# Remade engine orders, counted by changes of TensorE tiling, in an eight-core transformer block

## The chip, the cores and the metric

The kernel runs as one program on the 8 cores of a Trainium2 chip, four cores on each of its two dies. Every core has its own engines: PE (TensorE, matrix products), DVE (VectorE), ACT (ScalarE), POOL (GpSimd) and SP (SyncE, which here only issues transfers). The cores do not exchange anything. The metric is the device time of the slowest core, in microseconds (us), as the median of several executions.

## What is computed

For x of shape (4, 1024, 128), normalised along its last axis to xn, the block adds an attention and two feed-forward branches to x. Cut to what matters:

```python
q, k, v = split(xn @ Wqkv)                    # 16 heads of 8
Q, K = rope(q), rope(k)
attn = softmax(where(causal, Q @ K.T / sqrt(8), min))
a = (attn @ V) @ Wproj

mlp = silu(xn @ Wg + bg) * (xn @ Wu + bu) @ Wd + bd

qr = (xn @ Wq).reshape(b, t, 2, 4, 64)
sim = einsum('btphn,hkpn->pbthk', qr, keys)   # two halves, 64 keys each
sx, sy = top_k(sim, 8)                        # of each half
scores = top_k(sx[..., :, None] + sy[..., None, :], 8)   # 8 of 512 experts, per head
w = silu(xn . down_embed[idx]) * softmax(scores)
out = x + a + mlp + sum(w * up_embed[idx])
```

## The kernel before

**Tiling.** Two cores share one of the four sequences: a core owns every second token (512 queries, 4 tiles of 128) and computes keys and values for all 1024. Heads come in four groups of four (0 to 3). In the row dimension of PE the four heads of a group lie in four strips of 32 rows, so products of single heads run in four tiles of 32 rows by 128 columns. Heads 0 and 1 of a group are its half 0, heads 2 and 3 its half 1; the halves use different strips, and different pairs of PSUM banks if the order says so.

**Stages.** (1) x lands in two halves of 512 tokens; each half gets its moments (`st`), 1/sigma on POOL (`rs`), the normalised rows (`xv`), a transposition on PE (`xt`) and a copy by ACT (`Xt`). (2) Projections: `qk.0` (queries), `qk.1` and `qk.2` (keys of either half), `vm` (values), `su` and `sm` (router), `gt`, `up` and `dn` (feed-forward and expert input). Keys and queries are rotated (`rp`, `sw`, `rv` on DVE; `rq`, `ra` on POOL for `qk.2`) and split in two parts for precision: `c0` on ACT, and the remainder `v1` on DVE or `w1` on POOL. `sq` lays the parts out by group, and `ea` on ACT copies them to SBUF. (3) First maxima: `mx.h.k` multiplies queries and keys of group h (40 tasks, k from 0 to 9, odd k is half 1), and `mr.h.k` on DVE takes the row maxima from PSUM. After the tenth of a group, `ng` (DVE), `mt` (PE), `Mt` (ACT) and `lo` (DVE) put the negated maxima in two parts, and SP's transfers `nr.h.0` and `nr.h.1` write them into two rows of the queries of that group. (4) `sc.h.m.half` computes scores less maxima (40 tasks), `ex` on ACT takes the exponential, `pv.h.m` multiplies with the values, in tiles of 128 rows by 32 columns, and adds into `ybank`. (5) Beside it the router: the 8 best (`tp`, `cd`, `bs`), 512 sums per head (`ss` on POOL), their exponentials (`we` on ACT), those kept (`kp` on DVE), the sum over heads (`hs` on POOL). (6) Tail: `ct` transposes the experts' weights and `ge` (DVE) multiplies them in, `sl`, `yl`, `ye` and `yd` normalise the attention, `ac` adds all branches in one bank, `Ot` (DVE) adds the residual, SP stores.

**What sets the order.** The order of every engine is a list written out: `PE_ORDER`, `ACT_ORDER`, `DVE_ORDER`, `POOL_ORDER`, `SP_ORDER`. A word such as `mx.0.5@45` is a task and, for PE, the PSUM banks that it writes. `BEFORE` derives from the banks which task of DVE or ACT must have emptied them (`EMPTIED_BY`: `mr` for `mx`, `ex` for `sc`, `Sg` for `gt`, and so on). Every engine runs its list strictly in order, waiting on semaphores; nothing is reordered at run time.

**Tile configurations.** PE works in one of four shapes: the whole 128 by 128 array (projections, transposes, `sq`, `ac`, zero products), two tiles of 64 rows (`su`), four of 32 rows (`mx`, `sc`), or four of 32 columns (`pv`). Read along `PE_ORDER`, the shape changes 86 times in the kernel before.

**Zero products.** `wu.0`, `wu.1` and `wu.2` are `WARM_UP` = 25, 4 and 3 products of zeros; `fl` is one product of zeros that is added to (or stands ahead of) the sums in `ybank`. None of them changes a result.

The lines that the rest needs, beside those below (line numbers are the profile's): `WARM_UP` is line 67, `NUP` (two buffers for `up`) line 68.

Of the kernel before, what the change touches and what calls it, by code (L numbers as in the profile page):

```python
# [114 lines left out]
mx.0.5@45 mx.0.3@23 sq.0.1@1 sm.2@6 mx.0.6@45 mx.0.7@01 sq.2.0@3 sq.0.2@6 sq.1.1@4 mx.0.8@23 mx.0.1@01 dn.2@5 up.0@6
mx.0.4@45 mx.0.9@23 mx.0.0@01 sm.3@6 sq.1.2@5 dn.1@4 dn.3@3 vm.1@2 mx.1.7@01 mx.0.2@45 dn.0@6 sq.2.1@2 gt.2@5 mt.0@3
mx.1.3@01 sq.1.3@6 mx.1.1@45 mx.1.6@01 sq.2.2@2 sq.2.3@3 mx.1.0@45 up.1@6 mx.1.8@01 mx.1.5@23 sc.0.1.0@45 up.2@6
sc.0.0.0@45 mx.1.9@23 fl.0 fl.1 mx.1.2@01 sc.0.0.1@45 sq.0.3@6 sc.0.2.1@23 mx.1.4@45 sc.0.1.1@01 pv.0.0 mx.2.8@01
mx.2.3@45 up.3@6 sc.0.2.0@23 mx.3.2@01 mt.1@6 pv.0.1 sc.0.3.0@45 mx.2.4@23 sc.0.4.1@01 wu.2@6 sc.0.3.1@45 fl.6
mx.2.9@01 mx.2.5@23 sc.0.4.0@45 fl.4 fl.3 pv.0.2 mx.2.7@01 sc.1.0.0@45 pv.0.3 sc.1.0.1@23 mx.2.0@45 sc.1.1.1@01  # L120
ac.0@6 mx.2.2@23 mx.2.6@45 sc.1.2.1@01 fl.5 pv.0.4 sc.1.1.0@01 mx.2.1@23 pv.1.0 sc.1.3.0@45 sc.1.3.1@01 mx.3.0@23
fl.7 mt.2@5 ac.1 sc.1.2.0@01 mx.3.6@23 sc.1.4.1@45 fl.2 pv.1.1 sc.1.4.0@01 mx.3.5@45 pv.1.2 mx.3.3@23 sc.2.0.0@01
sc.2.1.0@45 pv.1.3 sc.2.1.1@23 mx.3.7@01 pv.1.4 mx.3.4@45 sc.2.0.1@01 sl.0.1@2 sl.0.0@3 mx.3.9@45 sc.2.2.0@01 pv.2.0
# [8 lines left out]
ea.0.2 ea.1.1 Sd.2 ui.0 ea.1.2 Sm.3 Sd.1 Vm.1 Sd.3 Sd.0 ea.2.1 Sg.2 Mt.0 be.0 ea.1.3 ea.2.2 be.2 ea.2.3 ln.0 ui.1
ex.0.1.0 be.1 ui.2 ex.0.0.0 we.0.0 ex.0.0.1 ea.0.3 ex.0.1.1 ex.0.2.1 be.3 ln.2 we.0.1 ui.3 ex.0.2.0 Mt.1 ln.1 we.0.2
ex.0.3.0 ex.0.4.1 ex.0.3.1 we.0.3 ex.0.4.0 we.1.0 ex.1.0.0 ex.1.0.1 ex.1.1.1 we.1.1 ln.3 ex.1.2.1 we.1.2 ex.1.1.0
we.1.3 ex.1.3.0 ex.1.3.1 Mt.2 we.2.0 ex.1.2.0 ex.1.4.1 we.2.1 ex.1.4.0 we.2.2 ex.2.0.0 ex.2.1.0 ex.2.1.1 Yc.0.1
# [1090 lines left out]
```

## Time and profile before

| | us |
|---|---|
| median of 3 runs (lowest to highest) | 117.51 (117.21 to 117.75) |
| the profiled execution, its own time | 117.37 |
| its span on the slowest core, core 6 | 115.6 |
| spans of the eight cores | 114.6 to 115.6 |
| PE busy | 109.0 (94%) |
| DVE busy | 92.5 (80%) |
| ACT busy | 79.6 (69%) |
| POOL busy | 62.8 (54%) |

The span runs from the first to the last instruction of the core; 1.8 us of the profiled execution's time lie around it. PE's busy time counts every product from its start to its modelled end, so products that overlap are counted once, and a busy engine is not one at its peak. The names in the rows are those of the program's buffers: `banks` and `ybank` are PSUM, `pmax` the maxima, `neg` their negated parts, `parts` the two-part queries and keys, `wsum` the experts' weights.

### The profile page before, as it was taken

Reading aid. Unit: us, or ns where it says so; the run is one execution under the profiler, and the core shown is the slowest. Engines: PE = TensorE matmul, PEld = TensorE weight load, DVE = VectorE, ACT = ScalarE, POOL = GpSimd, SP = SyncE. Lnnn points to the kernel's source line nnn. Section 1 sums busy time; section 2 is a strip of 40 time slices with the busy share of each in tenths; the row PEclk is TensorE's granted clock in tenths of the full one; section 3 lists DMA queues with packets and bytes.
Section 4 is the critical chain, followed back from the end, with each engine's and each line's share of the span. In section 5 each row is a group of like instructions: output and inputs, shape, how many; then the busy total and the mean of one; then the engine's idle time right before and its main releaser. Section 6 shows DMA issues by size and latency. Waiting matters only on the chain.

```text
span 115.6 us, 3064 instructions; the slowest of 8 cores (114.6 to 115.6 us)
## 1 busy us (share of the span) xinstructions
PE 109.0 (94%) x1258; PEld 64.4 (56%) x1258; DVE 92.5 (80%) x186; ACT 79.6 (69%) x132; POOL 62.8 (54%) x94
## 2 busy tenths in 40 slices
...
DVE  5665988999999879899999999998899998023321
...
PEclk9999999999999999999999999999999999999999
...
DMA packets 2494, 4.69 MB, mean 41 GB/s; under 512 B 432, under 2 KB 1072, under 8 KB 2480
## 3 DMA queue, kind: packets, MB, share of 16 engines
...
q10 hardware_dynamic: 416, 0.66, 2.7%
...
q14 instruction: 4, 0.03, 0.1%
...
## 4 chain that ended last, share of the span: by engine, by line
PE 80%; DVE 10%; DMA 5%; ACT 1%; issue 1%; SPq 0%
PE ybank L1081 15%; PE banks L1050 10%; PE banks L1014 9%; PE banks L999 9%; PE banks L1116 8%; DMA pT<-in_x 5%; PE banks L1032 4%; DVE parts L832 3%; PE banks L951 3%; PE banks L1061 3%; PE banks L976 3%; PE banks L955 2%; DVE pmax L844 2%; PE banks L953 2%; PE banks L1097 2%; PE ybank L932 2%
## 5 line engine op out<-in xcount | busy, mean ns | idle before, releaser
L844 DVE TENSOR_REDUCE pmax<-banks 128x2 f32<-128x1024 f32 (+1 forms) x40 | 47.7, 1219 | 4.1 <-PE banks L1032 2.0
L697 ACT ACTIVATE pT<-banks 128x896 f32<-128x896 f32 (+1 forms) x40 | 36.0, 936 | 5.3 <-PE banks L1061 5.0
L574 POOL TENSOR_TENSOR ssum<-sim 128x512 f32<-128x512 f32 x16 | 18.5, 1161 | 11.4 <-DVE wsum L879 11.4
L1081 PE MATMUL ybank<-pT,vaug 128*32 128x512 f32 (+7 forms) x256 | 19.8, 413 | 0.0
L1014 PE MATMUL banks<-ks,qs 24*128 24x512 f32 (+2 forms) x96 | 17.6, 435 | 0.2 <-DVE pmax L844 0.2
L1050 PE MATMUL banks<-qs,ks 26*128 26x64 f32 (+7 forms) x128 | 17.4, 353 | 0.0
L879 DVE SCALAR_TENSOR_TENSOR wsum<-ssum,best,wsum 128x512 f32<-128x512 f32 x16 | 16.4, 1035 | 0.0
L1050 PEld LDWEIGHTS banks<-qs,ks 26*128 26x128 f32 x128 | 9.7, 182 | 8.5 <-ACT pT L697 4.0
L1014 PEld LDWEIGHTS banks<-ks,qs 32*128 32x128 f32 (+1 forms) x96 | 7.7, 182 | 8.3 <-issue 3.4
L999 PE MATMUL banks<-xnT,ffn_in 128*128 128x512 f32 x24 | 12.3, 614 | 0.0
L740 ACT ACTIVATE wsum<-ssum,wbias 128x512 f32<-128x512 f32 x16 | 11.5, 719 | 1.0 <-POOL ssum L574 0.9
L587 POOL TENSOR_TENSOR coef<-coef,wsum 128x512 f32<-128x512 f32 x8 | 11.1, 1390 | 0.2
L921 PE MATMUL banks<-zero_cols 128*128 128x512 bf16 x32 | 9.0, 440 | 1.2 <-DVE zero_cols L779 1.2
L1081 PEld LDWEIGHTS ybank<-pT,vaug 128*32 128x32 f32 x256 | 6.4, 109 | 5.4 <-issue 3.1
L1061 PE MATMUL banks<-masks 32*128 32x32 bf16 x128 | 9.4, 176 | 0.0
L1061 PE MATMUL banks<-masks,mask_moved 32*128 32x32 bf16 x128 | 9.1, 176 | 0.0
L893 DVE TENSOR_TENSOR gT<-banks,gT 128x512 f32<-128x512 f32 x4 | 2.7, 689 | 7.2 <-PE banks L1097 7.2
L532 POOL TENSOR_TENSOR hT<-hT,xn 128x512 f32<-128x512 f32 x4 | 5.1, 1271 | 5.4 <-ACT xn L757 5.4
L1032 PE MATMUL banks<-masks,steps_ident 32*128 32x64 bf16 x256 | 7.9, 190 | 0.0
L653 ACT ACTIVATE ks<-banks 128x512 fp32r<-128x512 f32 x8 | 4.8, 596 | 4.4 <-PE banks L955 4.2
L1032 PEld LDWEIGHTS banks<-masks,steps_ident 32*128 32x128 bf16 x256 | 5.0, 93 | 2.8 <-issue 2.2
L1061 PEld LDWEIGHTS banks<-masks 32*128 32x128 bf16 x128 | 5.6, 93 | 1.5 <-issue 0.2
(115 smaller groups left out, 181.5 us busy)
## 6 DMA issues: line engine op xcount, KB each, us to landing
...
pT<-in_x SPq DMA_DIRECT2D x2, 256.0 KB, 4.5
...
res<-in_own SPq DMA_DIRECT2D x1, 256.0 KB, 9.6
out<-res SPq DMA_DIRECT2D x1, 256.0 KB, 2.0
```

Of the source, the lines that this page charges most:

```text
L574: g.tensor_tensor(ssum[:, m % NSS, :, :], s[:, h, 0:XI].unsqueeze(2).to_broadcast([P, XI, NKEYS]), s[:, RH + h:RH + h + 1, :].to_broadcast ...
L587: g.tensor_tensor(dst, dst, wsum[:, m % NWS, :], ALU.add).then_inc(out_sem, 1)
L697: a_.activation(pT[:, q % NPT, heads[0]:heads[-1] + 1, 0:cols.shape[2]], cols, ACT.Exp, scale=SCALE)\
L740: a_.activation(wsum[:, m % NWS, :], ssum[:, m % NSS, :, :].rearrange("p x y -> p (x y)"), ACT.Exp, bias=wbias[:, i, h:h + 1]).then_inc(ou ...
L844: v.tensor_reduce(dst, pair(("mx", h, k)).rearrange("p b (s w) -> p b s w", w=wd), axis=AX.X, op=ALU.max).then_inc(out_sem, 1)
L879: v.scalar_tensor_tensor(out=wt, in0=ssum[:, m % NSS, :, :].rearrange("p x y -> p (x y)"), scalar=best[:, i, h, KPH - 1:KPH], in1=wt, op0= ...
L999: t_.matmul(by_block(single(task)), ffn_in[:, a, f * P:(f + 1) * P], xnT_own, start=True, stop=True)\
L1014: ins = t_.matmul(bank[:, slot, at:at + wd], qs[r, h, i * P:(i + 1) * P], ks[r, h, k0:k0 + wd], start=at == 0, stop=False, skip_group_chec ...
L1032: ins = t_.matmul(cols, steps_ident[r, 96 - ROWS * q:96 + P - ROWS * q], seen[:, :, ROWS * own:ROWS * (own + 1)], start=False, stop=True, ...
L1050: ins = t_.matmul(bank[:, slot, at:at + TQ - OWN * kt], ks[r, gr, kt * P:(kt + 1) * P], qs[r, gr, OWN * kt:TQ], start=at == 0, stop=False, ...
L1061: ins = t_.matmul(bank[:, slot, at + ROWS * part:at + ROWS * (part + 1)], rows[r, :], ident_own[r, r], start=False, stop=True, skip_group_ ...
L1081: ins = t_.matmul(ybank[VS * j:VS * (j + 1), q0:TQ], vaug[:, kt, v0:v0 + VS], pT[:, q % NPT, j, at:at + TQ - q0], start=task == PV_FIRST[s ...
```

## The change

All five lists are replaced, and with them the banks of PE's tasks. The set of tasks is the same but for `wu.1`, which is gone (its four zero products stood between the two transpositions `xt.0` and `xt.1`), and `wu.0` has 20 products in place of 25. One wait is written differently, since the order of `ui` and of `hu` may now differ.

```diff
-WARM_UP = (25, 4, 3)
+WARM_UP = (20, 4, 3)
...
 PE_ORDER = """
-wu.0@1 xt.0@3 wu.1@5 qk.1@3 xt.1@6 qk.0@4 su@01 qk.2@6 sm.0@3 sm.1@2 vm.0@4 gt.3@3 sq.1.0@6 sq.0.0@1 gt.1@2 gt.0@0
...
 ACT_ORDER = """
-ld.5 ld.3 sb Xt.0 pk Xt.1 pq Su qc.2 c0.1 Sm.0 c0.0 Vm.0 Sm.1 ea.1.0 ea.0.0 Sg.3 Sg.1 Sg.0 c0.2 ea.0.1 Sm.2 ea.2.0
...
+ld.5 ld.3 Xt.0 pk sb Xt.1 Su pq qc.2 c0.1 Vm.0 Sm.0 Sg.0 c0.0 ea.1.0 Sd.0 Sm.1 ea.0.0 c0.2 Sd.1 Sd.2 Sm.3 ea.2.0
+ea.2.1 be.0 ea.1.1 ln.0 ea.0.1 Vm.1 we.0.0 we.0.1 we.0.2 Sm.2 ea.2.2 Sg.1 Sd.3 ea.0.2 Sg.2 Sg.3 Mt.0 ea.2.3 be.1
...
 DVE_ORDER = """
-z0 vy st.0 st.1 xv.0 xv.1 rp.1 sw.1 rv.1 rp.0 sw.0 rv.0 v1.1 v1.0 tp.0 sw.2 tp.1 bs.0 mr.0.5 mr.0.3 mr.0.6 mr.0.7
...
+z0 vy st.0 xv.0 st.1 xv.1 rp.1 sw.1 rv.1 rp.0 sw.0 v1.1 rv.0 tp.0 v1.0 sw.2 tp.1 mr.0.7 bs.0 mr.0.6 bs.1 mr.0.5 mr.0.8
+mr.0.3 zs.0 mr.0.0 mr.0.4 mr.0.1 mr.1.6 mr.1.8 mr.0.9 mr.0.2 tp.2 kp.0.0 ng.0 mr.1.5 mr.1.0 mr.1.3 mr.1.7 lo.0 tp.3
...
 SP_ORDER = """
-ld.0 ld.1 ld.2 ld.6 ld.4 ld.9 lm ld.7 ld.8 ld.10 ld.11 nr.0.0 nr.0.1 nr.1.1 nr.1.0 nr.2.1 nr.2.0 nr.3.0 nr.3.1 so
+ld.0 ld.1 ld.2 ld.6 ld.4 ld.9 lm ld.7 ld.8 ld.10 ld.11 nr.0.1 nr.0.0 nr.1.0 nr.1.1 nr.2.1 nr.2.0 nr.3.0 nr.3.1 so
...
+UPS = [t[1] for t in ACT_TASKS if t[0] == "ui"]
...
                     m = rank("ui", f)
                     if m > NUP:
-                        w.wait_ge(done["hu"], m - NUP)
+                        w.wait_ge(done["hu"], rank("hu", UPS[m - 1 - NUP]))
```

What the lists say, counted. Changes of tile configuration on PE: 86 before, 74 now; 19 of them ahead of the first scores (`sc.0.1.0`) in both. Places where a `mx` without mask products (k from 4 to 7) is directly followed by a four-tile task of the other half: 10 before, 7 now, of which after the first scores 7 and 5. Value products directly behind another: none before, 4 now. Loads of ACT's function tables: 2 before (at the start, and behind `Mt.0`); now 4 (at the start, ahead of `be.0`, `Sg.1` and `be.1`).

**PE at the start of the program.** `L939` (now `L927`) is a transposition, `L921` (`L909`) a zero product, `L976` (`L964`) is `qk`, `L962` (`L950`) `su`, `L983` (`L971`) `vm`, `L990` (`L978`) `sm`, `L999` (`L987`) one of `gt`, `up` and `dn`. Before:

```order
L921 MATMUL banks<-zero_cols 128x512 x25
L939 MATMUL banks<-consts,xn 128x128 x4
L921 MATMUL banks<-zero_cols 128x512 x4
L976 MATMUL banks<-xnT,wqkv 128x512
L939 MATMUL banks<-consts,xn 128x128 x4
L976 MATMUL banks<-xnT,wqkv 128x512
L962 MATMUL banks<-simw 128x64 x8
L976 MATMUL banks<-xnT,wqkv 128x512
L990 MATMUL banks<-wsim,xoT 128x512 x2
L983 MATMUL banks<-wqkv,xnT 128x128 x4
```

And now:

```order
L909 MATMUL banks<-zero_cols 128x512 x20
L927 MATMUL banks<-consts,xn 128x128 x4
L920 MATMUL ybank<-zero_cols 128x512
L964 MATMUL banks<-xnT,wqkv 128x512
L971 MATMUL banks<-wqkv,xnT 128x128 x4
L927 MATMUL banks<-consts,xn 128x128 x4
L950 MATMUL banks<-simw 128x64 x8
L964 MATMUL banks<-xnT,wqkv 128x512 x2
L978 MATMUL banks<-wsim,xoT 128x512
L987 MATMUL banks<-xnT,ffn_in 128x512 x2
```

The values' projection and one zero product moved ahead of the second transposition, and the queries' projection moved behind it and behind `su`.

**DVE between the maxima of group 0 and their second part.** `L844` (now `L832`) is `mr`, `L861` (`L849`) `tp`, `L867` (`L855`) `bs`, `L879` (now `L867`) `kp`, `L849` (now `L837`) `ng.0`, `L855` (now `L843`) `lo.0`. Before:

```order
L861 MAX top<-sim 128x8 x8
L867 MAX best<-cand 128x8 x4
L844 TENSOR_REDUCE pmax<-banks 128x2
L849 TENSOR_REDUCE nmax<-pmax 128x16
L844 TENSOR_REDUCE pmax<-banks 128x2
L867 MAX best<-cand 128x8 x4
L844 TENSOR_REDUCE pmax<-banks 128x2
L855 TENSOR_TENSOR neg<-banks,neg 16x128
```

And now:

```order
L832 TENSOR_REDUCE pmax<-banks 128x2 x4
L849 MAX top<-sim 128x8 x8
L867 SCALAR_TENSOR_TENSOR wsum,inside<-ssum,best,wsum 128x512
L837 TENSOR_REDUCE nmax<-pmax 128x16
L832 TENSOR_REDUCE pmax<-banks 128x2
L832 TENSOR_REDUCE pmax<-banks 128x2x2
L832 TENSOR_REDUCE pmax<-banks 128x2 x2
L843 TENSOR_TENSOR neg<-banks,neg 16x128
```

Twelve maxima stand ahead of `lo.0` before, sixteen now: two more of group 1 in front of `ng.0`, and four in place of two behind it.

**PE at the end.** `L1081` (now `L1069`) is `pv`, `L1097` (`L1085`) `ct`, `L1089` (`L1077`) `sl`, `L1116` (`L1104`) `ac`. Before, from the last exponentials' products on:

```order
L1081 MATMUL ybank<-pT,vaug 32x320 x4
L1081 MATMUL ybank<-pT,vaug 32x128 x4
L1097 MATMUL banks<-consts,coef 128x128 x4
L1081 MATMUL ybank<-pT,vaug 32x256 x4
L1081 MATMUL ybank<-pT,vaug 32x192 x4
L1097 MATMUL banks<-consts,coef 128x128 x4
L1116 MATMUL banks<-ffn_out,gT 128x128 x4
L1089 MATMUL banks<-ysum,consts 128x256 x2
```

And now:

```order
L1069 MATMUL ybank<-pT,vaug 32x128 x4
L1069 MATMUL ybank<-pT,vaug 32x448 x4
L1085 MATMUL banks<-consts,coef 128x128 x8
L1077 MATMUL banks<-ysum,consts 128x256
L1085 MATMUL banks<-consts,coef 128x128 x4
L1077 MATMUL banks<-ysum,consts 128x256
L1085 MATMUL banks<-consts,coef 128x128 x4
L1104 MATMUL banks<-ffn_out,gT 128x128 x8
```

All four transpositions `ct` now stand behind the last value product; three of them stood among the last value products.

## Rows read from the trace of the kernel before

**Rows 1.** The page: busy time, and the span in 40 slices.

```profile
PE 109.0 (94%) x1258; PEld 64.4 (56%) x1258; DVE 92.5 (80%) x186; ACT 79.6 (69%) x132; POOL 62.8 (54%) x94
...
DVE  5665988999999879899999999998899998023321
...
PEclk9999999999999999999999999999999999999999
```

**Rows 2.** The page: the chain that ended last, shares by engine.

```profile
PE 80%; DVE 10%; DMA 5%; ACT 1%; issue 1%; SPq 0%
```

**Rows 3.** Pieces of that chain in order: start us, us, what.

```profile
39.97 0.86 PE banks L999 x2
...
45.80 1.06 PE banks L999 x2
...
107.04 0.89 PE banks L1116 x8
```

**Rows 4.** Timeline of PE, two stretches: start us, us, engine, line, operation.

```profile
47.14 0.50 PE L1014 MATMUL banks<-ks,qs 24*128 24x512 f32 x2
...
47.26 0.45 PE L1050 MATMUL banks<-qs,ks 26*128 26x448 f32 x2
...
60.86 0.48 PE L1014 MATMUL banks<-ks,qs 24*128 24x512 f32 x2
61.14 0.47 PE L1050 MATMUL banks<-qs,ks 26*128 26x256 f32 x4
```

**Rows 5.** Timeline of the opening, all engines.

```profile
1.19 7.18 PE L921 MATMUL banks<-zero_cols 128*128 128x512 bf16 x25 [1.19 <-DVE zero_cols L779]
...
5.87 1.04 POOL L459 TENSOR_TENSOR rstd<-vareps,half_neg 128x4 f32<-128x4 f32 x1 [0.20 <-DVE vareps L794]
...
8.03 2.37 DVE L799 TENSOR_SCALAR xn<-pT,meanvar,rstd 128x128 f32<-128x128 f32 x8
...
12.78 1.12 PE L976 MATMUL banks<-xnT,wqkv 128*128 128x512 f32 x2 [0.69 <-ACT xnT L661]
...
16.41 0.69 DVE L828 TENSOR_TENSOR pT<-pT,yinv 128x512 f32<-128x512 f32 x1
...
16.54 0.60 ACT L673 ACTIVATE qk_row<-banks 128x512 f32<-128x512 f32 x1 [0.46 <-PE banks L976]
...
17.21 2.35 POOL L466 TENSOR_TENSOR pT<-qk_row,pT 128x1024 f32<-128x1024 f32 x1 [1.86 <-ACT qk_row L673]
...
17.68 3.88 DVE L832 TENSOR_TENSOR parts<-pT,parts 128x512 fp32r<-128x512 f32 x2 [0.58 <-ACT parts L677]
...
21.62 0.50 PE L955 MATMUL banks<-parts,sel 128*128 128x512 f32 x1 [0.48 <-DVE parts L832]
...
24.47 4.74 DVE L844 TENSOR_REDUCE pmax<-banks 128x2 f32<-128x1024 f32 x4
```

**Rows 6.** Timeline of DVE: around `lo.0`, and one `kp`.

```profile
41.75 1.23 DVE L844 TENSOR_REDUCE pmax<-banks 128x2 f32<-128x1024 f32 x1 [0.59 <-PE banks L1032]
42.89 0.27 DVE L855 TENSOR_TENSOR neg<-banks,neg 16x128 fp32r<-16x128 f32 x1
...
85.94 0.74 DVE L879 SCALAR_TENSOR_TENSOR wsum<-ssum,best,wsum 128x512 f32<-128x512 f32 x1
```

**Rows 7.** Issues on SP of group 3's maxima, and a landing of the page (KB, us).

```profile
91.02 1.09 SPq L421 DMA_DIRECT2D qs<-neg  x2
...
out<-res SPq DMA_DIRECT2D x1, 256.0 KB, 2.0
```

**Rows 8.** Timeline of ACT: the table load in the middle, and the last exponential.

```profile
41.72 1.28 ACT L605 ACT_TABLE_LOAD   x1
...
104.12 0.92 ACT L697 ACTIVATE pT<-banks 128x896 f32<-128x896 f32 x1 [0.70 <-PE banks L1061]
```

**Rows 9.** Timeline of PE, the last stretch.

```profile
106.39 0.66 PE L1097 MATMUL banks<-consts,coef 128*128 128x128 f32 x4
...
111.31 1.06 PE L1116 MATMUL banks<-ffn_out,gT 128*128 128x128 f32 x8
```

More of the change, by code:

```diff
@@ L113 @@
 PE_ORDER = """
-wu.0@1 xt.0@3 wu.1@5 qk.1@3 xt.1@6 qk.0@4 su@01 qk.2@6 sm.0@3 sm.1@2 vm.0@4 gt.3@3 sq.1.0@6 sq.0.0@1 gt.1@2 gt.0@0
[L115 to L123, printed above, removed]
@@ L128 @@
 """
 ACT_ORDER = """
-ld.5 ld.3 sb Xt.0 pk Xt.1 pq Su qc.2 c0.1 Sm.0 c0.0 Vm.0 Sm.1 ea.1.0 ea.0.0 Sg.3 Sg.1 Sg.0 c0.2 ea.0.1 Sm.2 ea.2.0
[L132 to L135, printed above, removed]
@@ new lines @@
+ea.1.2 ea.1.3 ui.0 ex.0.1.0 ui.1 ex.0.0.1 ea.0.3 ex.0.0.0 we.0.3 ui.2 ex.0.2.0 ln.1 ex.0.1.1 Mt.1 ex.0.2.1 be.3 be.2
+we.1.0 ex.0.3.0 we.1.1 ex.0.3.1 ex.0.4.0 ex.0.4.1 we.1.2 ln.2 ui.3 ex.1.0.1 we.1.3 ex.1.0.0 ex.1.2.0 ex.1.1.1 ex.1.2.1
+ex.1.1.0 ex.1.3.1 Mt.2 we.2.0 we.2.1 ex.1.4.0 ex.1.4.1 ln.3 ex.1.3.0 ex.2.0.0 ex.2.1.0 we.2.2 ex.2.1.1 Yc.0.1 Yc.0.0
+ex.2.0.1 yl.0.0 ye.0.0 yl.0.1 ex.2.4.0 we.2.3 we.3.0 ex.2.4.1 ex.2.3.0 Mt.3 ye.0.1 we.3.1 ex.2.2.1 ex.2.2.0 ex.2.3.1
+ex.3.2.0 we.3.2 ex.3.2.1 ex.3.0.0 ex.3.0.1 ex.3.3.1 ex.3.3.0 ex.3.4.0 we.3.3 ex.3.4.1 ex.3.1.1 ex.3.1.0 Yc.1.0 Yc.1.1
@@ L139 @@
+yl.1.0 yl.1.1 ye.1.0 ye.1.1
 """
 DVE_ORDER = """
-z0 vy st.0 st.1 xv.0 xv.1 rp.1 sw.1 rv.1 rp.0 sw.0 rv.0 v1.1 v1.0 tp.0 sw.2 tp.1 bs.0 mr.0.5 mr.0.3 mr.0.6 mr.0.7
-tp.2 mr.0.8 mr.0.1 mr.0.4 bs.1 mr.0.9 mr.0.0 tp.3 bs.2 mr.0.2 ng.0 mr.1.7 bs.3 mr.1.3 lo.0 mr.1.1 mr.1.6 zs.0 mr.1.0
-zs.2 mr.1.5 mr.1.8 mr.1.9 mr.1.2 kp.0.0 mr.1.4 zs.1 ng.1 mr.2.8 mr.2.3 zs.3 mr.3.2 lo.1 kp.0.1 mr.2.4 kp.0.2 mr.2.9
-mr.2.5 mr.2.7 kp.0.3 mr.2.0 kp.1.0 mr.2.2 mr.2.6 mr.2.1 kp.1.1 ng.2 mr.3.0 ci.0 lo.2 kp.1.2 kp.1.3 mr.3.6 mr.3.5
@@ L146 @@
-mr.3.3 kp.2.0 ci.1 mr.3.7 mr.3.4 kp.2.1 mr.3.9 kp.2.2 mr.3.1 mr.3.8 ng.3 kp.2.3 yd.0.1 ci.2 lo.3 kp.3.0 kp.3.1
-yd.0.0 kp.3.2 kp.3.3 ci.3 ge.0 ge.2 ge.3 ge.1 yd.1.1 yd.1.0 Ot
+z0 vy st.0 xv.0 st.1 xv.1 rp.1 sw.1 rv.1 rp.0 sw.0 v1.1 rv.0 tp.0 v1.0 sw.2 tp.1 mr.0.7 bs.0 mr.0.6 bs.1 mr.0.5 mr.0.8
+mr.0.3 zs.0 mr.0.0 mr.0.4 mr.0.1 mr.1.6 mr.1.8 mr.0.9 mr.0.2 tp.2 kp.0.0 ng.0 mr.1.5 mr.1.0 mr.1.3 mr.1.7 lo.0 tp.3
+mr.1.4 kp.0.1 mr.1.1 mr.1.9 mr.1.2 bs.3 ng.1 mr.2.9 zs.1 mr.2.8 kp.0.2 kp.0.3 bs.2 mr.3.2 lo.1 mr.2.3 kp.1.0 mr.2.0
```

19 lines of the change are left out of this document (8 added, 11 removed).

## The prediction

> **What bounds the kernel now.** I read the page first: PE is busy for 94% of the span, DVE for 80%, and DVE's slices stand at 8 or 9, with one 7, from the fifth to the thirty-third [rows 1]. So there are two engines near their limit, and DVE has nothing to spare while the maxima run. The chain that ended last is PE for 80% and DVE for 10% [rows 2]. I then went along PE's timeline. From 12.78, where `qk.0` begins [rows 5], to the end of its last product at 112.37 [rows 9], PE is almost never without work: what I find as waiting is 0.75 at `sq.0.0`, held by DVE's remainder `v1.0` [rows 5], and some 0.6 in small pieces behind the first scores, half of it where the chain leaves PE for DVE near 66. A change pays only if it takes work off PE, or time off what PE waits for.
>
> **What the change takes off PE.** A change of tile configuration has its price in the rows. A feed-forward product between two tasks of the same shape takes 0.86 from start to next start, one between two changes 1.06; with two products of 128 by 512 in each [rows 3]. So one change costs 0.10. An output sum with no change beside it takes 0.89 [rows 3]. Twelve fewer make -1.2, all behind the first scores. Some of it is handed back: a `mx` without masks that is followed by the other half costs almost nothing (its product at 47.14 and the scores at 47.26 run side by side, 0.12 apart), and followed or preceded by its own half about 0.3 (60.86 to 61.14, 0.28) [rows 4]. Behind the first scores there are two such places fewer, +0.6. Two zero additions (0.23 each, 512 columns at full clock; the 25 of `wu.0` give the rate, below) now stand ahead of the first scores, -0.46, and one up product (0.86) has moved behind them, +0.86; one hidden `mx` moved ahead, -0.05. From the first scores to the end of PE the kernel before takes 112.37 - 47.26 = 65.1 [rows 4, 9]. The new order has 65.1 - 1.2 + 0.6 - 0.46 + 0.86 - 0.05 = 64.85 there, -0.25.
>
> The four products of `wu.1` and five of `wu.0` cost nothing on the path: `wu.0` ends at 8.37 and PE then waits for x [rows 5], and `wu.1` filled a wait for the copy `Xt.0`. Taking them out gives nothing; what they may have covered is the clock (a rival below).
>
> **The opening.** DVE now normalises the first 512 tokens before it looks at the rest. 1/sigma is ready at 6.91 [rows 5], so `xv.0` begins at 7.0 in place of 8.03 and `xt.0` at 8.1, a good microsecond earlier; the second half's moments (1.5: eight short operations and a sum) end at 9.55, 1/sigma (1.04 on POOL) at 10.7, `xv.1` (1.1) at 11.85, against 10.40 before. PE fills this with `qk.1` and `vm.0`, then `xt.1` from 11.9, `su` (1.53) to 13.9, and `qk.0` starts at 13.9, 1.1 later than before [rows 5]. `qk.2` follows, its copy on ACT begins at 15.95 in place of 16.54 [rows 5], and POOL's rotation of it, 2.35 long, runs from 16.6 to 18.95. On DVE `rp.0` waits for `qk.0`: 15.1 to 16.4, `sw.0` to 17.1, and then comes `v1.1`, which again stands under POOL's rotation. Before, the two remainders took 3.88 together, where an operation of the same size with POOL idle (`rv.0`) took 0.69 [rows 5]; the first ended half a microsecond behind the rotation. I let `v1.1` end 0.6 behind it, at 19.6, and `v1.0`, which now stands behind `rv.0` and `tp.0`, run free at 21.4 to 22.2. `sw.2` and `tp.1` follow, and the first maximum starts at about 24.15, against 24.47 (with `bs.0` ahead of it) [rows 5]. DVE gains 0.3 at most; PE has spent the same time, and a wait of 0.35 at `sq.1.0` beside some 1.3 at `sq.0.0`.
>
> The Trainium skill (SBUF — State Buffer, section "Who interferes with whom") states that a VectorE instruction with two SBUF inputs contends with a GpSimd one that reads SBUF, under an exclusive lock. By that, `v1.0` runs free as I assumed. Were both remainders stretched to the mean of 1.98 wherever they stand, the first maximum would start a good microsecond later and the sum would be 119.4; the ends of the two remainders speak for the lock.
>
> **DVE up to the first scores.** This is where I expect the change to lose. The scores of group 0 need `lo.0`, and ahead of it DVE now has 16 maxima in place of 12. A maximum takes 1.23, and one follows the other after 1.14 to 1.18 (four in 4.74) [rows 5]. Four more make +4.6; `kp.0.0` (0.74 [rows 6]) and `zs.0` (0.15) are added, `tp.3` (1.1) and, net of `bs.0`, one `bs` (0.4) go behind: +4.0. DVE's own idle time ahead of `lo.0` was 1.3 (0.59, 0.47 and small pieces; the largest stands in [rows 6]); with PE running ahead of it I let 1.0 of that vanish. So `lo.0`, which ended at 43.16 [rows 6], ends at 43.16 - 0.3 + 4.0 - 1.0 = 45.9. The later maxima are not lost, since they need not be done afterwards, but until then PE cannot use its lead: it has three pairs of banks for maxima, and each next task on a pair waits for DVE. Without waits PE's own order would reach the first scores at about 46.6.
>
> SP now issues `nr.0.1` first, which needs `lo.0`, so `nr.0.0`, whose data are ready earlier, queues behind it. Two issues take 1.09 together, so the second starts 0.57 after the first, and the nearest landing is 2.0 after an issue [rows 7] (the landing of these small ones isn't in the trace; it may be shorter, and a bound from below is 1.5). First scores: 45.9 + 0.05 + 0.57 + 2.0 = 48.55, against 47.26 [rows 4]: **+1.3**. Its ends are +0 (DVE drops all idle time and the landing takes 1.5) and +2.
>
> **ACT and the tail.** ACT now loads its table four times, 1.28 each [rows 8]. The loads ahead of `be.0` and `Sg.1` fall where ACT waits for PE. The third stands between `Mt.0` and the copies that `sc.0.1.0`'s bank needs; by rows they end at about 47.8, inside the wait for the landing, so I cost it at nothing, and at 1 us if ACT is late there. The Trainium skill (ScalarE: Activation LUTs, section "What ACT_TABLE_LOAD costs") puts a switch at about 2.66 with a drain of 1.38. That would end the copies at 49.2, and the sum would be 119.0. The row decides: between the operations around it there is 1.3 in all.
>
> Behind `mt.3`, ACT has one more expert exponential and one inverse (1.1 together), and the four `ct` (0.49 each) stand behind the last value product, three of which filled waits before. The last exponential ended at 105.04 [rows 8] and PE 7.33 later; the new order has 0.96 + 4 x 0.49 + 2 x 0.43 + 4 x 0.89 + 2 x 0.45 + 0.17, or 8.4. Against that, `mt.3` stands 1.5 earlier in PE's work. Nothing to 0.8 remains; I take **+0.5**. And the small waits of 0.6 in the rest of the kernel before should go, since PE trails DVE there by more than before: **-0.6**.
>
> **Sum.** +1.3 - 0.25 + 0.5 - 0.6 = +0.95 on the profiled execution's 117.37: 118.3. That execution lies 0.14 under the median of 117.51, so on the median it is +0.8, or 0.7% slower.
>
> **Rivals.** (a) *PE's work decides, 116.2.* If DVE keeps up (the idle time vanishes and the issues land quickly), the first scores come at 46.6, PE's own time: -0.66 in place of +1.3, and with the rest -0.35 and a little of the tail's price the time is 116.2 to 116.4. For it: PE is 80% of the chain [rows 2]. Against it: DVE's slices are full [rows 1] and the count of maxima is not in doubt. It decides if `lo.0` ends before 44.0. (b) *The two cancel, 117.4.* Half of the delay of the first scores is regained, by shorter landings or because the product behind them find PE less held by banks. Nothing in the rows excludes it. (c) *The clock falls, 120.0.* PE now has only the transposition, one zero addition and part of `qk.1` between 7.3 and 10.3. At the start of the span 25 zero products took 7.18 [rows 5], the first at 0.43 a piece and the later at 0.22: two levels, 1.2 and 2.4 GHz. If an idle opening takes PE back to the lower level for as long as the first eight products had it (8 x 0.43 = 3.4), half of that in work is lost, 1.7: 118.3 + 1.7. The page's PEclk row stands at 9 throughout [rows 1], also where PE paused before (8.37 to 9.19), but no pause there is as long as the new one. (d) *The changes of configuration aren't saved*, because waits on banks hide them anyway: the 1.2 is missing, 119.5. (e) *A table switch stops ACT for twice its row*, and the one ahead of `be.1` delays the bank of the first scores: 0.7 more, 119.0.
>
> **Chances.** Forecast 0.40, (a) 0.24, (b) 0.20, (c) 0.07, (d) 0.06, (e) 0.03. A measurement of this kernel tells about 0.5% from no change. The forecast's own spread puts a good part below 118.1, so: slower by over 0.5%: 0.47; within 0.5%: 0.28; faster: 0.25. The range reaches down to (a) and up to (d): 116.1 to 119.7.
>
> **What would show it.** In the new trace: whole-array products between equal shapes at 0.86 and between changes at 1.06, with 74 changes (right if PE's total busy time falls by 2 us or more); the first DVE maximum at 24 to 24.5; `lo.0` ending at 45.5 to 46.3; the first score product (L1038) at 48 to 49, with a wait ahead of it; PE from there to its end 64.5 to 65.5; PEclk at 9 in all slices behind the first. The forecast is wrong if the first scores start before 47.3, or if DVE idles over 2 us between its first maximum and `lo.0`.

## The result: 1.5% faster where 0.7% slower was forecast

The changed kernel takes **115.76 us** (median of 4 runs, 115.54 to 115.98); the kernel before took 117.59 beside it (117.21 to 117.75). The ratio is 0.9849, with a 95% interval of 0.9813 to 0.9884. The forecast was 118.3, its range 116.1 to 119.7. The profiled execution took 115.97; its slowest core is core 7, with a span of 114.1 (112.8 to 114.1 on the eight). Medians, here and below, are over all executions of a run; ratios leave out a kernel's slow ones, in which cores showed a lower granted clock than in its others.

### The profile page after: what moved, and what is told of

Its sections match the earlier page's. It is cut to its first block, busy times and chain, and to the rows that moved or that the text cites. A ratio compares the mean times of both kernels' runs of the same rounds, so it can differ in the third digit from the quotient of the medians.

```text
span 114.1 us, 3046 instructions; the slowest of 8 cores (112.8 to 114.1 us)
## 1 busy us (share of the span) xinstructions
PE 106.9 (94%) x1249; PEld 63.9 (56%) x1249; DVE 86.3 (76%) x186; ACT 81.1 (71%) x134; POOL 62.2 (55%) x94
## 4 chain that ended last, share of the span: by engine, by line
PE 74%; DVE 11%; POOL 5%; DMA 4%; issue 2%; ACT 1%
PE ybank L1069 16%; PE banks L1002 11%; PE banks L1038 8%; PE banks L1104 8%; PE banks L987 6%; DMA pT<-in_x 4%; PE banks L1020 4%; PE banks L1049 3%; PE banks L939 3%; PE banks L943 2%; DVE parts L820 2%; PE banks L941 2%; POOL rstd L447 2%; PE ybank L920 2%; DVE xn L787 2%
## 5 line engine op out<-in xcount | busy, mean ns | idle before, releaser
L832 DVE TENSOR_REDUCE pmax<-banks 128x2 f32<-128x1024 f32 (+1 forms) x40 | 47.6, 1217 | 4.3 <-PE banks L1020 3.2
L1069 PE MATMUL ybank<-pT,vaug 128*32 128x512 f32 (+7 forms) x256 | 19.1, 412 | 0.0
L1002 PE MATMUL banks<-ks,qs 24*128 24x512 f32 (+2 forms) x96 | 18.7, 438 | 0.4 <-DVE pmax L832 0.3
L867 DVE SCALAR_TENSOR_TENSOR wsum<-ssum,best,wsum 128x512 f32<-128x512 f32 x16 | 12.3, 776 | 6.8 <-ACT wsum L728 6.8
L1038 PE MATMUL banks<-qs,ks 26*128 26x64 f32 (+7 forms) x128 | 16.7, 354 | 0.0
L987 PE MATMUL banks<-xnT,ffn_in 128*128 128x512 f32 x24 | 12.5, 623 | 0.0
L575 POOL TENSOR_TENSOR coef<-coef,wsum 128x512 f32<-128x512 f32 x8 | 10.1, 1273 | 1.2 <-DVE wsum L867 1.1
L1069 PEld LDWEIGHTS ybank<-pT,vaug 128*32 128x32 f32 x256 | 7.1, 109 | 4.9 <-issue 1.6
L909 PE MATMUL banks<-zero_cols 128*128 128x512 bf16 x23 | 7.8, 511 | 1.2 <-DVE zero_cols L767 1.2
L649 ACT ACTIVATE xnT<-banks 128x512 f32<-128x512 f32 x2 | 1.2, 602 | 7.6 <-PE banks L927 7.6
L987 PEld LDWEIGHTS banks<-xnT,ffn_in 128*128 128x128 f32 x24 | 4.0, 189 | 3.7 <-issue 2.4
L943 PE MATMUL banks<-parts,sel 128*128 128x512 f32 x12 | 5.0, 421 | 0.8 <-DVE parts L820 0.7
```

The source lines that it names most:

```text
L575: g.tensor_tensor(dst, dst, wsum[:, m % NWS, :], ALU.add).then_inc(out_sem, 1)
L832: v.tensor_reduce(dst, pair(("mx", h, k)).rearrange("p b (s w) -> p b s w", w=wd), axis=AX.X, op=ALU.max).then_inc(out_sem, 1)
L867: v.scalar_tensor_tensor(out=wt, in0=ssum[:, m % NSS, :, :].rearrange("p x y -> p (x y)"), scalar=best[:, i, h, KPH - 1:KPH], in1=wt, op0= ...
L987: t_.matmul(by_block(single(task)), ffn_in[:, a, f * P:(f + 1) * P], xnT_own, start=True, stop=True)\
L1002: ins = t_.matmul(bank[:, slot, at:at + wd], qs[r, h, i * P:(i + 1) * P], ks[r, h, k0:k0 + wd], start=at == 0, stop=False, skip_group_chec ...
L1038: ins = t_.matmul(bank[:, slot, at:at + TQ - OWN * kt], ks[r, gr, kt * P:(kt + 1) * P], qs[r, gr, OWN * kt:TQ], start=at == 0, stop=False, ...
```

## The profile after

The page of the changed kernel, against [rows 1, 2]: busy time, two rows of the 40 slices, and the chain by engine.

```profile
PE 106.9 (94%) x1249; PEld 63.9 (56%) x1249; DVE 86.3 (76%) x186; ACT 81.1 (71%) x134; POOL 62.2 (55%) x94
...
DVE  5355979998999999999999798998969642034711
...
PEclk9999999999999999999999999999999999999999
...
PE 74%; DVE 11%; POOL 5%; DMA 4%; issue 2%; ACT 1%
```

PE is 2.1 less busy, DVE 6.2. The clock is full, and PE still holds most of the chain. Pieces of that chain (start, us, what), against [rows 3]:

```profile
49.83 1.06 PE banks L987 x2
...
87.90 0.89 PE banks L1104 x8
```

The unit prices on the whole-array side are the old ones: 1.06 for a feed-forward product between two changes of shape, 0.89 for an output sum with none beside it.

The opening and the way to the first scores, in the timelines of PE, DVE and ACT on core 7 (start us, us, engine, line, operation), against [rows 4 to 6, 8]:

```profile
8.95 0.63 PE L927 MATMUL banks<-consts,xn 128*128 128x128 f32 x4 [0.77 <-PE banks L909]
...
17.88 2.44 DVE L820 TENSOR_TENSOR parts<-pT,parts 128x512 fp32r<-128x512 f32 x1
...
21.88 0.67 DVE L820 TENSOR_TENSOR parts<-pT,parts 128x512 fp32r<-128x512 f32 x1
...
24.45 1.23 DVE L832 TENSOR_REDUCE pmax<-banks 128x2 f32<-128x1024 f32 x1 [0.24 <-PE banks L1002]
...
46.17 1.28 ACT L593 ACT_TABLE_LOAD   x1
46.38 0.27 DVE L843 TENSOR_TENSOR neg<-banks,neg 16x128 fp32r<-16x128 f32 x1
...
47.46 0.23 ACT L714 ACTIVATE dif<-dif 128x32 f32<-128x32 f32 x1
...
48.53 0.29 PEld L1002 LDWEIGHTS banks<-ks,qs 32*128 32x128 f32 x4 [0.64 <-ACT ks L641]
...
49.18 0.47 PE L1038 MATMUL banks<-qs,ks 26*128 26x448 f32 x2
```

This part went nearly as forecast. x came 0.8 later on this core than on core 6 of the kernel before, from which the forecast was made; with that taken off, the first maximum starts at 23.65 (forecast 24.15), `lo.0` ends at 45.85 (45.9) and the first scores start at 48.38 (48.55). Over the six cores whose products are all recorded, x came at the same mean time in both kernels (4.4); the first maximum is 0.3 earlier, as forecast, `lo.0` ends 3.2 later (forecast 2.7), and the first scores moved from a mean of 46.86 to 48.54: **1.7 later**, where I had 1.3.

What was missed by more than half a microsecond lies behind them. For each task of PE I take its step, the time from its first product's start to that of the next task, and add the steps from the first scores to PE's end, by shape. They repeat from core to core within 0.05. (Where two tasks overlap, the border between their steps is drawn in order of start; the sum of a shape does not depend on it.) Ratios are against executions of the kernel before on the same chip.

| | whole array | value products | four tiles | sum | median | ratio [95%] |
|---|---|---|---|---|---|---|
| before | 20.92 | 18.52 | 25.66 | 65.1 | 117.59 | |
| changed | 20.20 | 18.04 | 23.43 | 61.7 | 115.76 | 0.985 [0.981, 0.988] |
| before, halves exchanged (e1) | 20.92 | 18.59 | 24.98 | 64.5 | 116.99 | 0.995 [0.993, 0.997] |
| changed, halves exchanged (e2) | 20.20 | 17.98 | 25.44 | 63.6 | 117.57 | 1.001 [0.999, 1.004] |
| changed, additions at borders (e5) | 21.25 | 18.06 | 23.59 | 62.9 | 117.11 | 0.995 [0.993, 0.997] |
| changed, additions inside pairs (e6) | 21.26 | 18.06 | 24.79 | 64.1 | 118.14 | 1.005 [1.003, 1.007] |
| changed, more pairs (e7) | 20.20 | 18.04 | 23.43 | 61.7 | 115.94 | 0.985 [0.983, 0.988] |

PE has no pause of its own there in the changed kernel; the stretch is 3.4 shorter (forecast: 0.25, and 0.1 more with the small waits and the tail), and 2.2 of it are four-tile tasks, for which the prediction had a loss.

## Are the four-tile tasks shorter because their neighbours are of different halves?

Counted along the lists, two directly adjacent four-tile tasks are of different halves 32 times and of the same half 11 times before, 39 and 7 times in the changed kernel. The prediction had counted only the places where the first of the two has no mask products (11 before, 7 of them behind the first scores; 7 and 5 now). Theory A: every pair of different halves overlaps. Theory B, its rival: the whole gain comes from the changes of shape. The heads' halves can be renamed without any other change of order, since both do equal work.

**e1.** The kernel before, with halves exchanged until 42 of the 43 pairs differ:

```diff
-sc.0.2.0@23 mx.3.2@01 mt.1@6 pv.0.1 sc.0.3.0@45 mx.2.4@23 sc.0.4.1@01
+sc.0.2.0@23 mx.3.3@01 mt.1@6 pv.0.1 sc.0.3.1@45 mx.2.4@23 sc.0.4.1@01
```

> The kernel before, with the two halves of some groups' maxima and scores swapped by name (PE, DVE and ACT lists alike), so that of 43 places where one four-tile task directly follows another, 42 have different halves in place of 32. Work, banks, changes of configuration (86) and the places in the lists stay. Theory A (neighbours of different halves overlap on PE, and my sum priced this too low): PE's four-tile tasks take about 1 us less from the first scores on, 0.4 to 0.9% faster. Theory B (the gain of the change is in its fewer changes of configuration and in DVE's part alone): within 0.3%.

Measured: 0.5% faster. The four-tile steps fall by 0.68 and nothing else moves.

**e2.** The changed kernel, with the halves of all `mx` exchanged, 23 pairs different and 23 the same:

```diff
-mx.3.5@45 sc.2.1.0@23 pv.1.3 mx.3.4@01 sc.2.1.1@23
+mx.3.4@45 sc.2.1.0@23 pv.1.3 mx.3.5@01 sc.2.1.1@23
```

> The changed kernel, with the halves of every maxima task swapped by name on PE and DVE: neighbours of different halves fall from 39 of 46 to 23, maxima without masks that are followed by the other half from 7 to 2. Nothing else differs. Theory A: four-tile tasks take 1.5 to 2.5 us more, so most of the gain of 1.5% goes (ratio to the kernel before 0.995 to 1.005). Theory B: ratio stays at 0.985 to 0.988.

Measured: the whole gain is gone, 117.57 against 115.76. The opening, the shapes and the counts of products are those of the changed kernel; only the four-tile steps rise, by 2.0 for 15 more pairs of one half behind the first scores. One such pair, PE's timeline of the changed kernel and then of e2 (where the lines stand 13 lower):

```profile
79.58 0.50 PE L1002 MATMUL banks<-ks,qs 24*128 24x512 f32 x2
79.58 0.47 PE L1038 MATMUL banks<-qs,ks 26*128 26x448 f32 x2
```

```profile
80.40 0.50 PE L1015 MATMUL banks<-ks,qs 24*128 24x512 f32 x2
80.74 0.37 PE L1051 MATMUL banks<-qs,ks 26*128 26x448 f32 x2
```

In different halves the two start together, in the same half 0.34 apart. Theory A holds: a pair of different halves is worth 0.13 here (2.0 by 15), 0.075 in the old order (0.68 by 9, none of them a hidden `mx`). The difference lies in the `mx` without masks: five that were followed by the other half no longer are, and together the eight take 2.96 in place of 1.83, 1.1 of the 2.0; the other ten pairs make 0.09 each. That the whole gain is gone does not mean that the pairs made all of it, since e2 has 19 pairs of one half behind the first scores where the kernel before has 10.

**e7.** Could more be had? The changed kernel with eight more exchanges, 43 pairs different and 3 the same:

> The changed kernel with the tasks of one half and the other exchanged at eight places, so that 3 neighbours of the same half are left (7 before) and 43 are of different halves (39). Theory A (a pair of different halves is 0.08 to 0.13 shorter than one of the same): 4 x 0.1 = -0.4, 115.4. Theory E (at this point DVE sets the pace, so work taken off PE is given back in waits): 115.8.

Measured: nothing, 0.985 as the changed kernel. Only one of the four pairs lay behind the first scores (the step of `sc.1.0.1` fell there from 0.41 to 0.11), and beside it one hidden `mx` (`mx.2.7`, 0.04) turned into an unhidden one (0.33). The sum stands at 23.43 as before. The other three lay ahead of the first scores, which did not come earlier (48.6 against 48.5, means of six cores).

## What does a change of configuration cost?

The prediction read 0.10 for each from whole-array products alone. Two runs on the changed kernel move the same seven zero additions, `fl.0` to `fl.6`: **e5** to places where a value product and a four-tile task meet anyway (81 changes), **e6** into the middle of seven pairs of four-tile tasks (88).

```diff
-pv.2.0 mx.3.1@01 sc.2.3.0@23 sc.2.4.1@45 fl.6 ac.1
+pv.2.0 fl.6 mx.3.1@01 sc.2.3.0@23 sc.2.4.1@45 ac.1
```

```diff
-pv.2.0 mx.3.1@01 sc.2.3.0@23 sc.2.4.1@45 fl.6 ac.1
+pv.2.0 mx.3.1@01 sc.2.3.0@23 fl.6 sc.2.4.1@45 ac.1
```

> The changed kernel with seven zero additions (fl.0 to fl.6) moved from beside whole-array tasks to places where a value product and a four-tile task already meet: 81 changes of configuration in place of 74, all pairs of four-tile tasks as they were. Theory B (a change costs about 0.10 on each side, in the task that ends and in the task that begins, so that an addition set between two groups that were already of different shapes costs only its own 0.10 more): +0.7, and 0.2 for fl.1, which now stands behind the first scores: 116.7. Theory P (the prediction's price of 0.10 for each change, on the whole-array side alone): the same 116.7; this run is the base for the next one. Theory D (changes cost nothing, the gain was all from the halves): 115.9.

> The same seven zero additions, each set between two directly adjacent four-tile tasks of different halves: 88 changes of configuration, seven such neighbours fewer (32). Theory P (0.10 for each change, none of the seven first tasks was hidden): 14 changes, +1.4, and 0.2 for fl.1: 117.4. Theory B (besides, the four-tile task ahead of the cut takes 0.10 longer and the one behind it 0.09 longer): +1.3 more, 118.6 to 118.7, and the sum of the four-tile tasks' steps behind the first scores rises by 1.2 to 1.4. Theory D: 115.9.

Measured: 117.11 and 118.14, the second between theory P's time and theory B's. On the whole-array side both pay the same 1.05 (`fl.1`, now behind the first scores, included). In e6 the four-tile tasks pay 1.20 besides, as only theory B had it. PE's timeline at the place of the diffs, in e5 and then in e6:

```profile
87.47 0.41 PE L1051 MATMUL banks<-qs,ks 26*128 26x320 f32 x2
...
87.80 0.38 PE L1051 MATMUL banks<-qs,ks 26*128 26x256 f32 x2
...
88.31 0.38 PE L1117 MATMUL banks<-ffn_out,hT 128*128 128x128 f32 x1
```

```profile
87.36 0.41 PE L1051 MATMUL banks<-qs,ks 26*128 26x320 f32 x2
...
87.87 0.39 PE L933 MATMUL ybank<-zero_cols 128*128 128x512 bf16 x1
88.19 0.47 PE L1051 MATMUL banks<-qs,ks 26*128 26x256 f32 x4
...
88.70 0.38 PE L1117 MATMUL banks<-ffn_out,hT 128*128 128x128 f32 x1
```

In e5 the second scores start 0.33 behind the first, and the output sum 0.51 behind the second. In e6 the addition starts 0.51 behind the first scores, takes 0.32, and the second scores again take 0.51. So the cut costs 0.18 in the scores ahead of it and nothing in those behind it, beside what the addition itself takes; over the seven cuts 0.17 each (1.20 by 7).

But such a cut does two things: it sets a change there, and it parts two tasks of different halves that overlapped. In the kernel before, the same two scores stand side by side in one half (core 7):

```profile
89.08 0.47 PE L1050 MATMUL banks<-qs,ks 26*128 26x320 f32 x4
...
89.50 0.45 PE L1050 MATMUL banks<-qs,ks 26*128 26x256 f32 x4
```

There the second start 0.42 behind the first. So of the 0.18 about 0.1 is the lost overlap, and 0.08 the change. The same three levels stand in the steps behind the first scores (medians over both kernels, e1, e2, e5 and e6, by what follows the task):

| four-tile task | the other half | its own half | another shape |
|---|---|---|---|
| scores of two key tiles (m = 2, 3, 4) | 0.33 | 0.43 | 0.51 |
| maxima with masks, one block (k = 2, 3, 8, 9) | 0.35 | 0.47 | 0.56 |
| maxima with masks, two blocks (k = 0, 1) | 0.48 | 0.59 | 0.68 |
| scores of one key tile (m = 0, 1) | 0.02 and more | 0.40 | 0.46 |
| maxima without masks (k = 4 to 7) | 0.01 and more | 0.34 | 0.43 |

The value products show it too: behind one another they take 0.78, ahead of a change 0.89. So a change costs 0.10 in a whole-array task on either side of it, and 0.08 to 0.11 in a task of small tiles that stands ahead of it. The prediction had the first alone. No run cuts a pair of one half, so the 0.08 is read from rows and was not tried by an edit.

## Do these two terms make the whole in the old order?

**e13, e14.** The kernel before with eight tasks moved next to their like (75 changes), the second one also with the halves of e1:

```diff
-sc.2.3.1@01 pv.2.2 sc.2.4.1@23 pv.2.3 sc.3.0.0@45 sc.3.0.1@01 ac.8.0 pv.2.4
+sc.2.3.1@01 sc.2.4.1@23 pv.2.2 pv.2.3 sc.3.0.0@45 sc.3.0.1@01 pv.2.4
```

> The kernel before with eight tasks moved next to tasks of their own shape (value products and transpositions in the last third, ac.3 and ac.8.0 behind ac.2, the scores behind wu.2 ahead of it), 75 changes of configuration in place of 86, opening and all zero products as they were. Theory B (a change costs about 0.10 on either side): 11 changes at 0.17 to 0.2, -1.9 to -2.2, 115.4. Theory P (0.10 for each, the prediction's): -1.1, 116.4. Theory S (what the changed kernel gains behind the first scores comes from other things, so that fewer changes in the old order are given back in waits): 117 or more.

> The same eight moves with the halves exchanged as in the run where that was the only edit (one neighbour of the same half left). If changes (about 0.17 to 0.2 each) and halves (-0.6 by that run's own sum) account for the fall together: PE's stretch behind the first scores is 65.1 - 2.0 - 0.6 = 62.5 and the time 114.8 to 115.0, below the changed kernel's, since the first scores are earlier here. If the price of a change is 0.10 alone: 63.4 and 115.8. If a third thing is needed: above 116.

Measured: 125.25 (ratio 1.064 [1.063, 1.066]) and 124.52 (1.059 [1.058, 1.060]), **7 us slower**. The waits of PE in e13 from its first scores on (what waited, for whom, us in total, times, longest):

```profile
PE banks L1116 <- DVE ysum L898: 2.2, 1, 2.2
PE banks L1050 <- ACT pT L697: 1.0, 2, 0.6
PE banks L1097 <- DVE gT L893: 0.9, 1, 0.9
PE banks L1050 <- DVE pmax L844: 0.9, 2, 0.5
```

PE now stands idle for 5.7 us in all (0.2 in the kernel before), the longest time at `ac.8.0` (`L1116`), and the granted clock falls for a while on all eight cores (on seven in e14). The moved tasks now stand ahead of their data, or no longer fill the time in which those of others are made. Theory S, that fewer changes alone are given back in waits, gave 117 or more; it is right in kind. The two runs don't price a change: on core 5 of e14, whose clock stayed full, the stretch is 69.5 with 5.9 idle, 4.4 more than in the kernel before, so the waits alone account for more than half of the loss. Its work is 63.6, 0.8 less than e1's, where the price of 0.10 gives 1.1 and that of 0.2 gives 2.2. Whether the two terms would come out in full in the old order stays open.

## Are the zero products free?

**e4** takes the four and five products out of the kernel before; **e9** puts them back into the changed one.

```diff
-WARM_UP = (25, 4, 3)
+WARM_UP = (20, 4, 3)
...
-wu.0@1 xt.0@3 wu.1@5 qk.1@3
+wu.0@1 xt.0@3 qk.1@3
```

> The kernel before, with wu.0 of 20 zero products in place of 25 and without wu.1 (4 products). My sum says nothing on the path: within 0.2%, PEclk full behind the first microseconds. Rival c (clock falls in the emptier opening): 1 to 1.5% slower and a lower granted clock in the slices behind the opening on some cores.

> The changed kernel with 25 zero products at the start in place of 20 and the four between the transpositions back. Theory Z (they are free, as the prediction said: PE waits for x and for a copy there): 115.8, first scores and PE's rest unchanged. Theory Y (they push the opening: the four take 0.9 where the new order has a zero addition and part of qk.1 in the same gap): +0.4 to +0.9, 116.2 to 116.7, with xt.1 or su later by as much.

Measured: e4 0.9976 [0.9961, 0.9991] in the eight of twelve executions in which the clock held. The other four took 120.4 to 121.0; in one of them, the profiled one, the granted clock of core 2 was 0.50 from 10.8 to 21.0. None of the 25 executions of the kernel before beside it took over 117.83. e9: 116.29, ratio 0.9888 [0.9872, 0.9905], so 0.5 us slower than the changed kernel. Its `xt.0` starts at 9.2 (mean of six cores) against 8.4, and the first scores at 49.1 against 48.5. In the new order DVE has the first rows ready before 25 products have run (core 7 of e9: at 8.46, the products end at 8.99).

**e3** moves seven of the kernel before's zero additions forward in the list, behind the nearest whole-array task ahead of them (79 changes); **e8** leaves all eight and `wu.2` out of the changed kernel; **e11** leaves out `wu.2` alone; **e10** only `fl.6` and `fl.2`, the last two. The edit of e11:

```diff
-mx.2.7@45 sc.1.0.0@23 wu.2@6 sc.1.2.0@01
+mx.2.7@45 sc.1.0.0@23 sc.1.2.0@01
```

> The kernel before, with seven of the eight zero additions (fl) moved directly behind the next whole-array task, which takes 7 changes of tile configuration away (86 to 79) and no work. If a change costs 0.10 us on the path: 0.7 us or 0.6% faster. If waits on banks take the place of it (rival d): within 0.2%.

> The changed kernel without its eight zero additions and the three zero products of wu.2: 72 changes of configuration. Their steps behind the first scores add up to some 2.1 (five at 0.23 to 0.32, wu.2 at 0.75 with its two changes). Theory W (they are work like any other): 113.8. Theory K (they keep the clock up): the granted clock falls to its lower level on some cores, as it did in the kernel before with the additions grouped, and the time rises above 117 in part or all of the runs.

> The changed kernel without the three zero products of wu.2 alone (0.75 with their two changes), all eight zero additions in place. Theory K1 (it was this gap that let the clock fall when all were left out: the fall began just there): a granted clock at the lower level on some cores from about 70 us, and a time above 117. Theory K2 (the zero additions do it): 115.1, clock full.

> The changed kernel without the zero additions fl.6 and fl.2, the last two, both beside an output sum. Their steps are 0.23 each, so 115.3 if they are only work (theory W). If they hold the clock up as those in the middle do (theory K), it falls on some cores behind 90 us, with 3 us or more on these and a time above 117.

Measured: e3 123.25, e8 123.09, e11 120.89, e10 115.66. In the first three the granted clock falls to 0.5, the lower of the two levels, on two or three of the eight cores of the profiled execution, in the middle of the kernel. It fell on some core in 6 of 7 executions of e3, in 8 of 8 of e8 and in 9 of 9 of e11, and in none of the four of the changed kernel or the 25 of the kernel before beside e3.

The cores on which the clock held tell what the products cost without it. In e11 the stretch behind the first scores is 61.7 as in the changed kernel: the whole-array steps lose 0.75, and the four-tile steps take it back in a wait. In e8 it is 61.0: of 1.9 that the whole-array steps lose, 1.2 come back. In e3 it is 65.5, 0.4 more than before: the whole-array steps gain 0.6 by the seven changes that are gone, and the other tasks lose 1.0, with PE idle for 0.9 in place of 0.2. That is the prediction's rival (d) in this small change of the old order. In e10 it is 61.4, 0.25 less. The stretches of e11 on core 4, where it fell, and on core 1, where it held (busy us by engine, granted clock, DMA share, GB/s):

```profile
66.00:70.00 4.00, 3.46 (x45) 2.24 (x41) 3.36 (x4) 3.06 (x4) 4.00 (x5) 0.87 0.02 4
70.00:76.00 6.00, 6.00 (x71) 3.13 (x74) 3.88 (x9) 2.65 (x3) 3.94 (x6) 0.50 0.00 0
```

```profile
66.00:70.00 4.00, 3.46 (x57) 2.32 (x49) 3.38 (x4) 3.59 (x5) 4.00 (x4) 1.00 0.02 4
70.00:76.00 6.00, 6.00 (x121) 3.81 (x122) 6.00 (x12) 4.23 (x7) 5.19 (x7) 1.00 0.00 0
```

Both cores pause by 0.54 in the first stretch. The one wait of it that counts is here, in PE's timeline of core 4:

```profile
67.43 0.50 PE L1015 MATMUL banks<-ks,qs 32*128 32x512 f32 x2 [0.49 <-ACT pT L698]
```

Where the changed kernel runs `wu.2`, e11 waits for an exponential, so the three products cost no time. Theory K1 was right on the clock; K2's 115.1 would not have come with a full clock either. In e3 PE was busy for 6.15 of the 6.6 us ahead of the fall and for 14.07 of the 14.4 us in which the clock stood at 0.53 (core 0); on core 1, where it held, for 6.20 and 14.14. What decides between two such cores no run shows. The last two additions held nothing: e10's clock is full.

## What held the first scores, and the best version

**e12** issues `nr.0.0` first and lets ACT make two copies ahead of `be.1` and its table load:

```diff
-nr.0.1 nr.0.0 nr.1.0
+nr.0.0 nr.0.1 nr.1.0
...
-ea.2.3 be.1 ea.1.2 ea.1.3 ui.0
+ea.2.3 ea.1.2 ea.1.3 be.1 ui.0
```

> The changed kernel with the transfer nr.0.0 issued ahead of nr.0.1, and ACT's be.1, with the table load ahead of it, behind the copies ea.1.2 and ea.1.3. Theory L (the prediction's: the landing of nr.0.0 sets the first scores): they start 0.57 earlier against lo.0, 115.2. Theory M (in the changed kernel PE reaches sc.0.1.0 only as the data do: the product ahead of it starts 0.65 before, and waits for a copy of ACT): 0.1 to 0.2 earlier, 115.6 to 115.7.

Measured: 115.65, ratio 0.9829 [0.9806, 0.9852], not to be told from the changed kernel's by the time alone. On core 7 the first scores start 25.13 behind `mx.0.7` (23.08 to 48.21), 25.28 in the changed kernel (23.90 to 49.18); over the cores 0.18 earlier in the mean. Theory L wanted 0.57, so the landing did not set them; theory M was right. PE's wait for the copy is gone as well, and with both gone no more than this was gained.

**e15** joins e10 and e12:

> The changed kernel with the two edits that were each 0.1 us faster than it or so: without fl.2 and fl.6, and with nr.0.0 ahead of nr.0.1 and be.1 behind the two copies. They concern different stretches, so they add up: PE's stretch behind the first scores 61.4, the first scores 0.1 earlier, 115.4. If the late zero additions held anything up, the clock falls behind 90 us.

Measured: 115.55 (115.02 to 116.57, 6 runs), ratio 0.9833 [0.9796, 0.9869]. PE's stretch is 61.55, 0.14 less than in the changed kernel, with the clock full. It is the lowest median of all, but no measurement here tells it from the changed kernel's.

## Why the prediction was wrong, step by step

- **What bounds the kernel:** right. PE's end moved from a mean of 111.95 to 110.22 over the six cores, 1.73 of the 1.83 gained.
- **The opening:** right, 0.3 gained on DVE. `v1.1` ended 0.54 behind POOL's rotation (17.41 to 19.78 here), and `v1.0` took 0.67 with the rotation done, which agrees with what the Trainium skill (SBUF — State Buffer, section "Who interferes with whom") says of the lock.
- **The first scores, +1.3:** right in sign and nearly in size (+1.7), but by luck in part, since the step that was to hold them did not: not the landing of `nr.0.0` but PE's own order, with 0.64 of waiting for an ACT copy, stood last. The landing's 2.0, taken from the nearest row, was too long: `nr.0.0` is issued at 47.40 here, and the scores that need it start 1.78 later. `lo.0` came 0.5 later than its sum said.
- **Table loads:** right in that none of them bounds the kernel. The copy ahead of the load ends at 46.15, the load begins at 46.17, and the next ACT operation starts 1.29 later; a further drain as in the Trainium skill (ScalarE: Activation LUTs, section "What ACT_TABLE_LOAD costs") does not show. The load's delay does, in the copy that PE then waits for.
- **Changes of configuration, -1.2: the first step that failed.** The whole-array side gave just that: 20.92 + 0.86 for the up product - 0.46 for the two additions = 21.32, measured 20.20, -1.12. The other side, in the tasks of small tiles, was left out: value products -0.48, and for the four-tile tasks, whose groups fell from 28 to 25, -0.5 by the 0.17 that e6 shows for a cut (lost overlap included).
- **Hiding, +0.6: failed.** I counted places in the list, not in the trace. Of the seven `mx` of that kind before, two were not hidden (0.29 and 0.50), and of the five afterwards two took 0.26 and 0.23. All `mx` without masks behind the first scores take 1.97 before (nine) and 1.83 after (eight): -0.1 in place of +0.6.
- **Neighbours of different halves, beyond the `mx` without masks: not in the sum at all.** Rows 4 show the overlap at such a `mx`, and I took it for a property of these. With masks and between scores it works too, less visibly (0.33 against 0.42 from the first scores to the second, in the rows above). Behind the first scores, 10 pairs of one half became 4: -0.5 by e1's 0.075 and the 0.09 of e2's pairs with masks.
- **Small waits, -0.6: too small.** PE's idle time behind the first scores falls from 0.18 to nothing. But the four-tile steps of the kernel before are in all 2.1 longer than the table above gives for their neighbours (hidden tasks taken at 0.01 or 0.02), those of the changed kernel 0.9: `sc.1.1.0` took 0.70 (0.45 now), `mx.3.4` 0.50 (0.23 now), `mx.3.3` 0.54 (0.35 now), `sc.1.0.1` 0.31. That is -1.2, where the sum had -0.6 here and +0.6 for the hiding, whose tasks are among them. How much of it are waits and how much is overlap that did not come about, no run shows.
- **ACT and the tail, +0.5: failed.** The last exponential ends at 102.6, and 8.25 pass from there to PE's end (8.4 in the prediction). But it now stands ahead of PE: `pv.3.0`, `pv.3.4` and `pv.3.3` run between the last scores and the product that needs it, and PE has no pause to its end.
- **Zero products, 0: half wrong.** In the old order they cost 0.28 (0.1 to 0.5 by the interval), in the new 0.5. The prediction's own `xt.0` at 8.1 needed the five out of the way.
- **The clock, rival (c):** it did not happen here, but it does in the old order without them (e4, four executions of twelve).

Put together, the stretch behind the first scores: -0.46 + 0.86 - 1.12 - 0.48 - 0.5 - 0.5 - 1.2 = -3.4, as measured. Edits priced the whole-array side of a change (e5), the cut of a pair (e6) and the pairs (e1, e2); the value products' 0.48 and the 1.2 are readings of steps that no edit tried. The first scores moved 1.7 the other way, as forecast, so the miss is wholly in the work behind them. Rival (a)'s time, 116.2, was nearly met, but not its way: `lo.0` did not end before 44.0, and the first scores were late.
